# A Mamba-2 block with a mixture of experts on one core: the second head group in a decay bank, LayerNorm statistics one step ahead, SiLUs and gating reordered

## The chip, the cores and the metric

The kernel runs on one core of one Trainium2 chip. The metric is the device time of one execution in microseconds (us). Five engines work side by side and wait for each other through semaphores: TensorE (PE; its weight loads are shown as PEld), VectorE (DVE), ScalarE (ACT), GpSimd (POOL) and SyncE (SP), which here issues the transfers between HBM and SBUF. Matmul results lie in PSUM, in eight banks of 128 x 512 fp32.

## The reference, cut to what matters

The layer is a pre-norm block: a Mamba-2 mixer, then a mixture of experts, each with a residual. The input is 2 sequences of 2048 tokens of 512 numbers.

```python
def mixer(u):                                   # u: layernorm(x)
    zxbcdt = u @ W_in.T                         # 512 -> 1024 z, 1024 x, 64 B, 64 C, 8 dt
    dt = softplus(dt + dt_bias)
    xBC = silu(causal_conv4(xBC) + b_conv)      # per channel, 4 taps
    Y = ssd(x * dt, A * dt, B, C)               # within a chunk, and the carried state
    g = (Y + x * D) * silu(z)                   # 8 heads of 128
    return (g * rsqrt(mean(g*g) + eps) * norm_w) @ W_out.T

x = x + mixer(layernorm(x))
x = x + experts(layernorm(x))                   # 12 experts, top 2, capacity 427
```

## The kernel before, in words

The change touches the mixer alone. The mixer takes the 4096 tokens in 16 blocks of 256 and runs 17 steps. In step n the front half of block n (projection, convolution, SiLU) runs beside the back half of block m = n - 1 (scan, gating, output projection) and the end of block n - 2 (residual, second LayerNorm, expert logits). Each engine has one fixed program, written out by hand as a function `step` per engine; an engine takes its instructions strictly in that order and waits at semaphores. So the order of the calls in `step` is what sets the order of the work.

On TensorE a step has 17 projection pieces (`piece`, line 387: 12 matmuls of 256 columns each, 9 for x, B and C and 8 for z), and between them the back half: `states`, four calls of `heads` (two heads each, lines 542 and 550), four calls of `project` (line 581), transposes, and at the end of the step `squares` (line 566). The next step begins with `dts` (lines 410, 411) and `b_turn` (line 482).

The eight PSUM banks are two each for transposes (TP), projection pieces (IP), decays (LB, banks 4 and 5) and states and head results (YB, banks 6 and 7). `states` of half q fills YB[q]. `carry` of half q on VectorE (line 1116, four instructions) folds YB[q] into the running state, SM for q = 0 and SN for q = 1. `heads` g writes its result to YB[g % 2], so group 1 writes YB[1] and waits for `carry` of half 1, which still reads that bank. `gated` on VectorE (lines 1123 and 1128) reads the result of a head group and multiplies by the SiLU of z; ScalarE then rounds it (`high`, line 762), VectorE takes the rest (`low_part`, line 1133), and `project` needs both. The LB banks hold the decays until ScalarE has taken their exponentials (`decay`, semaphore a_l), and later in the step the output projection.

On VectorE `convs` are the convolution taps (line 1012), `norm1_stats` the statistics of the first LayerNorm (lines 918, 925, 927), `sums` (line 1138) reads what `squares` made. On ScalarE `evac` takes a projection piece out of PSUM, `silu` and `gate_silu` are the SiLUs of x and of z, and `root(0, n)` makes the inverse root for the first LayerNorm. GpSimd makes the decay terms AH, AL (line 334), masks M (line 343), keeps the state (line 350) and adds squares (lines 359 and 361). The input block U is loaded by SP (line 262) once `u_turn` on TensorE has read the block before it; `squares`, the last work of a step on TensorE, stands behind `u_turn` and two `project` calls.

The lines on which the prediction turns, in `heads` and in VectorE's `step`:

```python
                if g < 2:
                    pe.wait_ge(v_s, n * 8 + 4 * g + 4)
                else:
                    pe.wait_ge(v_y, n * 4 + g - 1)
```

```python
                if back:
                    carry(m, c, 1)
                if front and more:
                    norm1_stats(n + 1)
```

Of the kernel before, what the change touches and what calls it, by code (L numbers as in the profile page):

```python
# [23 lines left out]
P = 128  # L24
# [6 lines left out]
BT = 256  # L31
# [57 lines left out]
def mixer(nc, u, w_in, conv_w, conv_b, dt_b, a_log, d_skip, norm_w, w_out, gate, table, out_d, xn_d, TOP, REV, U):  # L89
# [5 lines left out]
    with ctx:  # L95
# [5 lines left out]

        bank = [ctx.enter_context(nc.psum_tensor(f"bank{k}", [P, 512], F32)) for k in range(8)]
        TP, IP, LB, YB = bank[0:2], bank[2:4], bank[4:6], bank[6:8]

        WH, WL = sb("WH", [P, DC, PROJ - HEADS], F32R), sb("WL", [P, DC, PROJ - HEADS], F32R)
        WD = sb("WD", [P, DC, 2 * HEADS], F32R)
# [120 lines left out]
        def known(n):  # L227
            return isinstance(n, int)
# [150 lines left out]
        def _(pe):  # L379
# [149 lines left out]
            def heads(n, b, g):  # L529

                pe.wait_ge(g_m, (n + 1) * 4) if g == 0 else None
                pe.wait_ge(v_cd, (n + 1) * 2) if g == 0 else None
                if g < 2:
                    pe.wait_ge(v_s, n * 8 + 4 * g + 4)
                else:
                    pe.wait_ge(v_y, n * 4 + g - 1)


                def within(first):
                    for k, h in enumerate(pair(g)):  # L540
                        for q in range(Q):
                            mm = nc.tensor.matmul(YB[g % 2][:, k * BT + q * P:k * BT + (q + 1) * P], XD[:, q, h * P:(h + 1) * P], M[:, q, h, :],  # L542
                                                  start=first and k == 0 and q == 0, stop=not first and k == 1 and q == Q - 1)
                    return mm

                def carried(first):
                    for k, h in enumerate(pair(g)):
                        half = slice(64 * (h % 2), 64 * (h % 2) + 64)
                        for q in range(Q):
                            mm = nc.tensor.matmul(YB[g % 2][:, k * BT + q * P:k * BT + (q + 1) * P], S[b][q][half, h // 2, :],  # L550
                                                  CD[half, h // 2, q * P:(q + 1) * P], start=first and k == 0 and q == 0, stop=not first and k == 1 and q == Q - 1)
                    return mm


                if g == 1:
                    carried(True)
                    within(False).then_inc(p_y, 1)
                else:
                    within(True)
                    carried(False).then_inc(p_y, 1)  # L560

            def squares(n, b):
                pe.wait_ge(g_sq, n + 1)
                pe.wait_ge(v_y, n * 4 + 3)
                for q in range(Q):
                    mm = nc.tensor.matmul(YB[0][:, q:q + 1], XC[b][:, pair(0)[0], q * P:(q + 1) * P], ones, start=True, stop=True)
                mm.then_inc(p_ss, 1)

            def project(n, g):

                pe.wait_ge(a_gh, n * 4 + g + 1)
                pe.wait_ge(v_gl, n * 4 + g + 1)
                if g == 0:
                    pe.wait_ge(a_l, n * 4 + 4)
                if known(n) and n == 0 and g == 0:
                    pe.wait_ge(v_wo, HEADS)
                for q in range(Q):
                    t = slice(q * P, (q + 1) * P)
                    for k, h in enumerate(pair(g)):
                        for i, (x, w) in enumerate(((GH, OL), (GL, OH), (GH, OH))):  # L580
                            mm = nc.tensor.matmul(LB[q][:, :], x[g % 2][:, k, t], w[:, h, :], start=g == 0 and k == 0 and i == 0,  # L581
                                                  stop=g == 3 and k == 1 and i == 2)
                mm.then_inc(p_out, 1)
# [79 lines left out]
        def _(act):  # L663
# [100 lines left out]
            def square(n, b, g):  # L764
                act.wait_ge(v_gl, n * 4 + g + 1)
                nc.scalar.activation(XC[b][:, two(g), :], XC[b][:, two(g), :], ACT.Square).then_inc(a_sq, 1)  # L766
# [22 lines left out]
            def step(n, b):  # L789
                front, back, end, more = parts(n, b)  # L790
                m, c = n - 1, 1 - b

                def evacs(*which):
                    if front:
                        for k in which:
                            evac(n, b, k)
                            if known(n) and n == 0 and 2 <= k < 2 + DC:
                                gates_high(k - 2)

                if end:  # L800
                    root(1, n - 2)
                if front:
                    steps(n)
                if back:
                    suffix(m)
                evacs(0)
                if front:
                    soft(n, 0)
                evacs(1)
                if end and front:  # L810
                    root(2, n - 2)
                evacs(2)
                if front:
                    soft(n, 1)
                evacs(3)
                if end and front:
                    norm2(n - 2)
                if back:
                    decay(m, 0)
                    decay(m, 1)  # L820
                if end and front:
                    xn_turned(n - 2)
                evacs(4, 5)
                if not front:
                    exps(0)
                if back:
                    decay(m, 2)
                    decay(m, 3)
                if end and not front:
                    root(2, n - 2)  # L830
                    norm2(n - 2)
                evacs(6, 7, 8)
                if front and more:
                    root(0, n + 1)
                if front:
                    for k in range(7):
                        silu(n, b, k)
                for g in range(4):
                    for k in (2 * g, 2 * g + 1):
                        if front:  # L840
                            gate_silu(n, b, k)
                        if known(n) and n == 0:
                            out_high(k)
                    if front and g == 1:
                        silu(n, b, 7)
                        silu(n, b, 8)
                    if front and more and g == 1:
                        norm1(n + 1)
                    if back:
                        high(m, c, g)  # L850
                        if g:
                            square(m, c, g - 1)
                    if end and not front and g == 2:
                        xn_turned(n - 2)
                if back:
                    square(m, c, 3)
                if front and more:
                    u_high(n + 1)
                if front:
                    nc.scalar.preload_act_table_set(EXP_LN)  # L860
# [22 lines left out]
        def _(dve):  # L883
# [43 lines left out]
                nc.vector.tensor_scalar(RS[k][:, 0, :], mv[:, :, 1], EPS, None, ALU.add).then_inc(v_rs[k], 1)  # L927


            def stage1(n):  # L930
                return n * 4 if known(n) and n <= 1 else n * 8 - 8

            def stage2(n):
                return n * 8 + (12 if not known(n) or n < BLOCKS - 2 else 8 if n == BLOCKS - 2 else 4)

            def norm1_stats(n):
                dve.wait_ge(d_u, (n + 1) * 16)
# [181 lines left out]
            def gated(n, b, g):  # L1119

                dve.wait_ge(p_y, n * 4 + g + 1)
                for k, h in enumerate(pair(g)):
                    op = nc.vector.scalar_tensor_tensor(XC[b][:, h, :], XC[b][:, h, :], DSK[:, h:h + 1], YB[g % 2][:, k * BT:(k + 1) * BT],
                                                        ALU.mult, ALU.add)
                op.then_inc(v_y, 1)
                dve.wait_ge(v_y, n * 4 + g + 1)
                dve.wait_ge(a_piece, n * NC + NX + 2 * g + 2)
                nc.vector.tensor_tensor(XC[b][:, two(g), :], SZ[:, two(g), :], XC[b][:, two(g), :], ALU.mult).then_inc(v_g, 1)
# [29 lines left out]
            def step(n, b):  # L1158
# [3 lines left out]
                def convs(*which):  # L1162
                    if front:
                        conv(n, b, which)
# [36 lines left out]
                    probabilities(0)  # L1201
                if back:
                    carry(m, c, 1)
                if front and more:
                    norm1_stats(n + 1)
                if not front:
                    norm2(n - 2)
                convs(5, 6)
                if back:
                    gated(m, c, 0)  # L1210
                    gated(m, c, 1)
                    low_part(m, c, 0)
                if front and more:
                    norm1(n + 1)
# [22 lines left out]
                    logit(n - 2, b)  # L1237
                if front and more:
                    u_low(n + 1)

            norm1_stats(0)
            norm1(0)
# [501 lines left out]
```

## Time and profile before

| | |
|---|---|
| Median of 3 runs | 1239.3 us (1234.11 to 1241.57) |
| Profiled execution, its own time | 1241.84 us |
| Span of its trace, first to last instruction | 1240.0 us |
| Busy share of the span | PE 88%, PEld 78%, DVE 73%, ACT 47%, POOL 36% |
| Mean granted TensorE clock | 0.918 of full speed |

The profile shows for each engine when it was busy and, ahead of an instruction that waited, how long the engine sat idle and which instruction released it. Times in the rows are us from the start of the span; a start and a duration come first. "x8" means that eight like instructions are drawn together. The mixer takes the first 1031 us, the experts the rest. A matmul's duration is longer than the distance to the next one, since they are pipelined.

### The profile page before, as it was taken

Reading aid. Unit: us, or ns where it says so; the run is one execution under the profiler, and the core shown is the slowest. Engines: PE = TensorE matmul, PEld = TensorE weight load, DVE = VectorE, ACT = ScalarE, POOL = GpSimd, SP = SyncE. Lnnn points to the kernel's source line nnn. Section 1 sums busy time; section 2 is a strip of 40 time slices with the busy share of each in tenths; the row PEclk is TensorE's granted clock in tenths of the full one; section 3 lists DMA queues with packets and bytes.
Section 4 is the critical chain, followed back from the end, with each engine's and each line's share of the span. In section 5 each row is a group of like instructions: output and inputs, shape, how many; then the busy total and the mean of one; then the engine's idle time right before and its main releaser. Section 6 shows DMA issues by size and latency. Waiting matters only on the chain. (4 is left out here: it accounts for less than half of the span.)

```text
span 1240.0 us, 20527 instructions
## 1 busy us (share of the span) xinstructions
PE 1085.5 (88%) x7476; PEld 963.8 (78%) x7476; DVE 910.1 (73%) x2178; ACT 578.1 (47%) x1325; POOL 445.6 (36%) x322
## 2 busy tenths in 40 slices
PE   5799999999999999999999999999999664597840
PEld 5688888898988988888888888989888553475530
DVE  7786969696969696969686868787877668586430
ACT  5644545454545454545454545454454223285430
POOL 2222323232323323231414141414140514777863
PEclk9899999999999999999999999999999685598775
DMA  8100111011111011010101020102010021399875
GB/s 258 35 1 25 44 35 36 35 35 35 35 35 36 35 35 43 27 52 18 54 16 65 5 69 2 69 1 69 1 53 1 35 96 35 110 221 205 160 102 66
DMA packets 42900, 70.89 MB, mean 57 GB/s; under 512 B 7866, under 2 KB 14778, under 8 KB 42786
## 3 DMA queue, kind: packets, MB, share of 16 engines
q1 hardware_dynamic: 33490, 48.17, 11.8%
q0 software_dynamic: 9312, 21.44, 9.3%
q8 instruction: 58, 0.95, 0.3%
q14 instruction: 40, 0.33, 0.1%
HBM read 42.20 MB, written 28.44 MB: 57 GB/s over the span
## 5 line engine op out<-in xcount | busy, mean ns | idle before, releaser
L387 PE MATMUL bank<-uL,WH 128*128 128x256 f32 x1088 | 327.5, 301 | 8.0 <-ACT XC L714 6.1
L387 PE MATMUL bank<-uH,WL 128*128 128x256 f32 x1088 | 310.5, 285 | 0.0
L387 PE MATMUL bank<-uH,WH 128*128 128x256 f32 x1088 | 310.0, 285 | 0.0
L387 PEld LDWEIGHTS bank<-uL,WH 128*128 128x128 f32 x1088 | 210.4, 193 | 24.9 <-ACT XC L714 11.3
L387 PEld LDWEIGHTS bank<-uH,WL 128*128 128x128 f32 x1088 | 210.3, 193 | 1.4
L387 PEld LDWEIGHTS bank<-uH,WH 128*128 128x128 f32 x1088 | 209.9, 193 | 0.0
L1012 DVE SCALAR_TENSOR_TENSOR XC<-RAW,CW,XC 128x256 f32<-128x256 f32 x384 | 181.5, 540 | 0.0
L730 ACT ACTIVATE SZ<-bank 128x256 f32<-128x256 f32 x128 | 47.2, 379 | 194.7 <-PE bank L387 194.7
L706 ACT COPY RAW<-bank 128x256 f32<-128x256 f32 x144 | 54.1, 376 | 179.2 <-DVE XC L1012 89.1
L350 POOL COPY S<-SN 128x512 f32<-128x512 f32 x16 | 9.8, 611 | 306.4 <-PE bank L550 306.4
L334 POOL TENSOR_TENSOR AH<-A1H,TAB 128x1024 fp32r<-128x1024 f32 x31 | 62.0, 2000 | 156.4 <-PE bank L507 143.8
L359 POOL TENSOR_TENSOR XC<-XC 128x512 f32<-128x512 f32 x48 | 62.2, 1297 | 154.6 <-ACT XC L766 152.4
L343 POOL TENSOR_TENSOR M<-M,CBM 128x512 f32<-128x512 f32 x64 | 86.3, 1368 | 63.1 <-ACT M L738 63.1
L581 PE MATMUL bank<-OL,GH 128*128 128x512 f32 x256 | 104.3, 407 | 0.4 <-ACT GH L762 0.4
L581 PE MATMUL bank<-OH,GL 128*128 128x512 f32 x256 | 101.3, 396 | 0.0
L581 PE MATMUL bank<-OH,GH 128*128 128x512 f32 x256 | 101.2, 395 | 0.0
L1133 DVE TENSOR_TENSOR GL<-XC,GH 128x512 fp32r<-128x512 f32 x64 | 44.3, 692 | 77.0 <-ACT GH L762 77.0
L1396 POOL DMA_INDIRECT out<-YS,TO x48 | 75.0, 1563 | 31.9 <-issue 16.3
L1012 DVE SCALAR_TENSOR_TENSOR BC<-RAW,CW,BC 128x256 f32<-128x256 f32 x48 | 81.6, 1701 | 1.1
L542 PE MATMUL bank<-M,XD 128*128 128x128 f32 x512 | 77.6, 300 | 2.3 <-POOL M L343 1.9
L542 PEld LDWEIGHTS bank<-M,XD 128*128 128x128 f32 x512 | 70.4, 210 | 7.4 <-POOL M L343 2.2
L714 ACT ACTIVATE XC<-bank,CB_,CW 128x256 f32<-128x256 f32 x128 | 74.0, 578 | 0.0
(227 smaller groups left out, 2342.8 us busy)
## 6 DMA issues: line engine op xcount, KB each, us to landing
U<-u SPq DMA_DIRECT2D x16, 512.0 KB, 3.7
X<-u SPq DMA_DIRECT2D x16, 512.0 KB, 3.7
out<-X SPq DMA_DIRECT2D x16, 512.0 KB, 2.8
normed<-XN SPq DMA_DIRECT2D x16, 512.0 KB, 2.8
W<-w SPq DMA_DIRECT2D x12, 256.0 KB, 3.6
W<-w SPq DMA_DIRECT2D x24, 128.0 KB, 4.1
XC<-w_in SPq DMA_DIRECT2D x2, 512.0 KB, 6.3
XD<-w_in SPq DMA_DIRECT2D x2, 512.0 KB, 7.9
```

Of the source, the lines that this page charges most:

```text
L334: pool.tensor_tensor(part, src[:, q * HEADS:(q + 1) * HEADS].bitcast(F32).rearrange("p (h o) -> p h o", o=1).to_broadcast([P, HEADS, P]), ...
L343: pool.tensor_tensor(part, part, CBM[:, s // 2, :].rearrange("p (o l) -> p o l", o=1).to_broadcast([P, 4, P]), ALU.mult).then_inc(g_m, 1)
L359: pool.tensor_tensor(XC[b][:, two(0), :], XC[b][:, two(0), :], XC[b][:, two(g), :], ALU.add).then_inc(g_part, 1)
L387: mm = nc.tensor.matmul(out, w[:, c, wcols], x[:, c, ucols], start=k == 0, stop=k == 3 * DC - 1)
L542: mm = nc.tensor.matmul(YB[g % 2][:, k * BT + q * P:k * BT + (q + 1) * P], XD[:, q, h * P:(h + 1) * P], M[:, q, h, :], start=first and k = ...
L581: mm = nc.tensor.matmul(LB[q][:, :], x[g % 2][:, k, t], w[:, h, :], start=g == 0 and k == 0 and i == 0, stop=g == 3 and k == 1 and i == 2)
L706: nc.scalar.copy(RAW[:, ring(c), 3:3 + BT], src).then_inc(a_raw, 1)
L714: nc.scalar.activation(dst, src, ACT.Identity, bias=CB_[:, c:c + 1], scale=CW[:, c, 3:4]).then_inc(a_piece, 1)
L730: nc.scalar.activation(SZ[:, GATE[k], :], IP[(NX + k + 1) % 2][:, 0:BT], ACT.Silu).then_inc(a_piece, 1)
L1012: op = nc.vector.scalar_tensor_tensor(dst, RAW[:, ring(c), k:k + BT], CW[:, c, k:k + 1], dst, ALU.mult, ALU.add)
L1133: nc.vector.tensor_tensor(GL[g % 2][:, :, :], XC[b][:, two(g), :], GH[g % 2][:, :, :].bitcast(F32), ALU.subtract).then_inc(v_gl, 1)
L1396: pool.indirect_dma_start(out_d, bass.IndirectOffsetOnAxis(ap=TO[r][0:WIDTH[q], q:q + 1], axis=0), YS[r][0:WIDTH[q], q, :], None, compute_ ...
```

## The change

Four things are altered, all in the mixer.

1. Head group 1 writes its result to the decay bank LB[0] instead of YB[1], and group 3 to YB[0] instead of YB[1] (`HB`). Group 1 now waits for the last `decay` (a_l) and no longer for `carry` of half 1; group 2, now the first to write YB[1], waits for that `carry`; group 3 waits for `gated` of group 0. `squares`, which writes YB[0], waits for all four `gated`; the first `project`, which writes LB[0], also waits for `gated` of group 1.
2. `norm1_stats` moves from the middle of VectorE's step n - 1 to the end of its step n - 2, behind `u_low`. Block 1 keeps its place in step 0.
3. VectorE gates groups 0 and 1 directly behind `carry`, ahead of the taps `convs(5, 6)`; `low_part` 0 stays behind those taps.
4. ScalarE runs `root(0, n + 1)` behind the evacuation of piece 6 rather than 8, and mixes the first two SiLUs of z in between those of x; SiLUs 5 and 6 come behind `high` 0.

```diff
+        HB = YB[0], LB[0], YB[1], YB[0]
...
-                if g < 2:
-                    pe.wait_ge(v_s, n * 8 + 4 * g + 4)
+                if g == 0:
+                    pe.wait_ge(v_s, n * 8 + 4)
+                elif g == 1:
+                    pe.wait_ge(a_l, n * 4 + 4)
+                elif g == 2:
+                    pe.wait_ge(v_s, n * 8 + 8)
                 else:
-                    pe.wait_ge(v_y, n * 4 + g - 1)
+                    pe.wait_ge(v_y, n * 4 + 1)
...
             def squares(n, b):
                 pe.wait_ge(g_sq, n + 1)
-                pe.wait_ge(v_y, n * 4 + 3)
+                pe.wait_ge(v_y, n * 4 + 4)
...
                 if g == 0:
                     pe.wait_ge(a_l, n * 4 + 4)
+                    pe.wait_ge(v_y, n * 4 + 2)
...
-                evacs(6, 7, 8)
+                evacs(6)
                 if front and more:
                     root(0, n + 1)
+                evacs(7, 8)
                 if front:
-                    for k in range(7):
-                        silu(n, b, k)
+                    silu(n, b, 0)
+                    gate_silu(n, b, 0)
+                    silu(n, b, 1)
+                    silu(n, b, 2)
+                    gate_silu(n, b, 1)
+                    silu(n, b, 3)
+                    silu(n, b, 4)
                 for g in range(4):
                     for k in (2 * g, 2 * g + 1):
-                        if front:
+                        if front and g:
                             gate_silu(n, b, k)
...
+                    if front and g == 0:
+                        silu(n, b, 5)
+                        silu(n, b, 6)
...
                 if back:
                     carry(m, c, 1)
-                if front and more:
-                    norm1_stats(n + 1)
+                if n == 0:
+                    norm1_stats(1)
                 if not front:
                     norm2(n - 2)
-                convs(5, 6)
                 if back:
                     gated(m, c, 0)
                     gated(m, c, 1)
+                convs(5, 6)
+                if back:
                     low_part(m, c, 0)
...
                 if front and more:
                     u_low(n + 1)
+                if n + 2 < BLOCKS:
+                    norm1_stats(n + 2)
```

Where the diff reads `YB[g % 2]` in `heads` and `gated`, it now reads `HB[g]`; `stage1` and `stage2` count the same semaphore for the new order.

TensorE in a middle step, head groups 0 and 1, before (M and XD are the part within a chunk, CD with S0 and SM the carried part; the names in brackets are semaphores):

```order
L542 MATMUL bank6<-M,XD 128x128 [waits v_s,v_cd,g_m]
L542 MATMUL bank6<-M,XD 128x128 x3
L550 MATMUL bank6<-CD,S0 128x128
L550 MATMUL bank6<-CD,SM 128x128
L550 MATMUL bank6<-CD,S0 128x128
L550 MATMUL bank6<-CD,SM 128x128
L550 MATMUL bank7<-CD,S0 128x128 [waits v_s]
L550 MATMUL bank7<-CD,SM 128x128
```

and the same place in the changed program:

```order
L549 MATMUL bank6<-M,XD 128x128 [waits v_s,v_cd,g_m]
L549 MATMUL bank6<-M,XD 128x128 x3
L557 MATMUL bank6<-CD,S0 128x128
L557 MATMUL bank6<-CD,SM 128x128
L557 MATMUL bank6<-CD,S0 128x128
L557 MATMUL bank6<-CD,SM 128x128
L557 MATMUL bank4<-CD,S0 128x128 [waits a_l]
L557 MATMUL bank4<-CD,SM 128x128
```

The order of the matmuls is the same; the bank and the semaphore of group 1 are others.

VectorE in the middle of a step, from the `carry` of half 1 (SN) on, before (BN_STATS to RS<-MV are `norm1_stats`, RAW and TAIL belong to `convs`, the rows with DSK and SZ to `gated`, GL to `low_part`):

```order
L1116 SCALAR_TENSOR_TENSOR SN<-SM,ECE,bank 128x128 x3
L918 BN_STATS ST<-U 128x6 [waits d_u]
L918 BN_STATS ST<-U 128x6
L925 BN_AGGR MV<-ST 128x2 [waits v_st] x2
L927 TENSOR_SCALAR RS<-MV 128x2 [waits v_st]
L1002 COPY RAW<-TAIL 128x2x3 [waits a_raw]
L1004 COPY TAIL<-RAW 128x6 [waits v_ct]
L1012 SCALAR_TENSOR_TENSOR XC<-RAW,CW,XC 128x256 [waits a_piece] x2
L1012 SCALAR_TENSOR_TENSOR XC<-RAW,CW,XC 128x256 [waits v_ct] x4
L1123 SCALAR_TENSOR_TENSOR XC<-XC,DSK,bank 128x256 [waits p_y]
L1123 SCALAR_TENSOR_TENSOR XC<-XC,DSK,bank 128x256
L1128 TENSOR_TENSOR XC<-SZ,XC 128x2x256 [waits a_piece,v_y]
```

and now:

```order
L1135 SCALAR_TENSOR_TENSOR SN<-SM,ECE,bank 128x128 x3
L1142 SCALAR_TENSOR_TENSOR XC<-XC,DSK,bank 128x256 [waits p_y]
L1142 SCALAR_TENSOR_TENSOR XC<-XC,DSK,bank 128x256
L1147 TENSOR_TENSOR XC<-SZ,XC 128x2x256 [waits a_piece,v_y]
L1142 SCALAR_TENSOR_TENSOR XC<-XC,DSK,bank 128x256 [waits p_y]
L1142 SCALAR_TENSOR_TENSOR XC<-XC,DSK,bank 128x256
L1147 TENSOR_TENSOR XC<-SZ,XC 128x2x256 [waits a_piece,v_y]
L1021 COPY RAW<-TAIL 128x2x3 [waits a_raw]
L1023 COPY TAIL<-RAW 128x6 [waits v_ct]
L1031 SCALAR_TENSOR_TENSOR XC<-RAW,CW,XC 128x256 [waits a_piece] x2
L1031 SCALAR_TENSOR_TENSOR XC<-RAW,CW,XC 128x256 [waits v_ct] x4
L1152 TENSOR_TENSOR GL<-XC,GH 128x512 [waits p_out,a_gh]
```

The five instructions of the statistics have left this place, and both gated groups stand ahead of the taps.

VectorE at the end of a step and the beginning of the next (uL is `u_low`, RS<-bank is `sums`), before:

```order
L948 TENSOR_TENSOR uL<-bank,uH 128x512 [waits a_uh,p_piece]
L948 TENSOR_TENSOR uL<-bank,uH 128x512 [waits a_uh]
L1138 TENSOR_SCALAR RS<-bank 128x2 [waits p_ss]
L905 TENSOR_TENSOR RS<-RS 128x2 [waits a_rs1]
L907 TENSOR_TENSOR RS<-RS 128x2 [waits v_rs1]
```

and now:

```order
L967 TENSOR_TENSOR uL<-bank,uH 128x512 [waits a_uh,p_piece]
L967 TENSOR_TENSOR uL<-bank,uH 128x512 [waits a_uh]
L935 BN_STATS ST<-U 128x6 [waits d_u]
L935 BN_STATS ST<-U 128x6
L942 BN_AGGR MV<-ST 128x2 [waits v_st] x2
L944 TENSOR_SCALAR RS<-MV 128x2 [waits v_st]
L1157 TENSOR_SCALAR RS<-bank 128x2 [waits p_ss]
L922 TENSOR_TENSOR RS<-RS 128x2 [waits a_rs1]
```

The statistics, with their wait for the loaded block (d_u), now stand ahead of `sums` on VectorE.

## Rows read from the trace of the kernel before

**Rows 1.** The page: busy tenths of TensorE and its granted clock, in 40 slices.

```profile
PE   5799999999999999999999999999999664597840
PEclk9899999999999999999999999999999685598775
```

**Rows 2.** Waits of TensorE: whom it waited for, us in total, times, longest.

```profile
PE bank L550 <- DVE SN L1116: 15.4, 15, 1.0
...
PE bank L387 <- ACT SZ L730: 1.7, 1, 1.7
```

**Rows 3.** Windows, one per step, from one `squares` to the next.

```profile
core 0: us, PE busy (x) PEld busy (x) DVE busy (x) ACT busy (x) POOL busy (x), PEclk, DMA share, GB/s
117.88:178.93 61.05, 60.01 (x437) 54.57 (x436) 48.10 (x119) 29.84 (x70) 18.25 (x14) 0.97 0.10 35
...
362.07:421.91 59.84, 58.73 (x438) 53.16 (x437) 48.11 (x119) 30.04 (x70) 18.26 (x14) 1.00 0.10 36
...
785.76:846.77 61.01, 60.00 (x438) 54.66 (x437) 48.09 (x119) 29.83 (x70) 18.26 (x14) 0.97 0.11 36
```

**Rows 4.** Windows, the same columns: the stretch behind the wait in one step.

```profile
511.68:514.95 3.27, 3.27 (x18) 3.27 (x17) 3.24 (x9) 3.20 (x8) 0.00 (x0) 0.52 0.00 0
```

**Rows 5.** Timeline of TensorE around head groups 0 and 1 (start, duration, instruction).

```profile
506.38 1.06 PE L542 MATMUL bank<-M,XD 128*128 128x128 f32 x8
...
508.14 0.38 PE L550 MATMUL bank<-CD,SM 64*128 64x128 f32 x2
509.56 0.48 PE L550 MATMUL bank<-CD,S 64*128 64x128 f32 x2 [1.03 <-DVE SN L1116]
```

**Rows 6.** Timeline of VectorE in the middle of the same step.

```profile
508.39 1.11 DVE L1116 SCALAR_TENSOR_TENSOR SN<-SM,ECE,bank 128x128 f32<-128x128 f32 x4
509.42 1.27 DVE L918 BATCH_NORM_STATS2 ST<-U 128x6 f32<-128x512 f32 x2
...
511.41 2.46 DVE L1012 SCALAR_TENSOR_TENSOR XC<-RAW,CW,XC 128x256 f32<-128x256 f32 x6
513.79 0.86 DVE L1123 SCALAR_TENSOR_TENSOR XC<-XC,DSK,bank 128x256 f32<-128x256 f32 x2
514.68 0.69 DVE L1128 TENSOR_TENSOR XC<-SZ,XC 128x512 f32<-128x512 f32 x1
```

**Rows 7.** Timeline of ScalarE in the same step.

```profile
511.26 0.20 ACT L669 ACTIVATE RS<-RS 128x2 f32<-128x2 f32 x1 [1.53 <-DVE RS L927]
...
514.20 1.94 ACT L724 ACTIVATE XC<-XC 128x256 f32<-128x256 f32 x6
...
521.25 0.39 ACT L730 ACTIVATE SZ<-bank 128x256 f32<-128x256 f32 x1 [1.04 <-PE bank L387]
```

**Rows 8.** Timeline of all engines at the second turning of x in the same step.

```profile
530.60 1.28 DVE L1028 TENSOR_TENSOR XD<-bank,DT 128x512 f32<-128x512 f32 x2
...
532.55 0.71 PE L449 MATMUL bank<-TAB,XC 128*128 128x128 f32 x5
```

**Rows 9.** The tile U, from 100 to 850 us: its 13 loads.

```profile
DMA to landing us min/median/max: 3.6/3.7/3.8
```

**Rows 10.** Timeline of all engines where one step ends and the next begins.

```profile
537.33 0.37 SPq L262 DMA_DIRECT2D U<-u  x1
...
541.47 1.90 POOL L334 TENSOR_TENSOR AH<-A1H,TAB 128x1024 fp32r<-128x1024 f32 x1
...
543.29 0.16 DVE L1138 TENSOR_SCALAR RS<-bank 128x2 f32<-128x2 f32 x1 [2.67 <-PE bank L566]
543.33 1.90 POOL L334 TENSOR_TENSOR AL<-A1L,TAB 128x1024 fp32r<-128x1024 f32 x1
...
544.05 0.38 PE L482 MATMUL bank<-TAB,BC 128*128 128x128 f32 x2
```

**Rows 11.** Timeline of all engines in the last step: statistics beside work of GpSimd.

```profile
979.12 2.85 POOL L343 TENSOR_TENSOR M<-M,CBM 128x512 f32<-128x512 f32 x2 [6.89 <-ACT M L738]
...
979.53 1.28 DVE L918 BATCH_NORM_STATS2 ST6b<-X 128x6 f32<-128x512 f32 x2
...
981.17 0.83 DVE L927 TENSOR_SCALAR RS<-MVb 128x2 f32<-128x2 f32 x1
```

More of the change, by code:

```diff
@@ L541, in within @@
                         for q in range(Q):
-                            mm = nc.tensor.matmul(YB[g % 2][:, k * BT + q * P:k * BT + (q + 1) * P], XD[:, q, h * P:(h + 1) * P], M[:, q, h, :],
+                            mm = nc.tensor.matmul(HB[g][:, k * BT + q * P:k * BT + (q + 1) * P], XD[:, q, h * P:(h + 1) * P], M[:, q, h, :],
                                                   start=first and k == 0 and q == 0, stop=not first and k == 1 and q == Q - 1)
@@ L549, in carried @@
                         for q in range(Q):
-                            mm = nc.tensor.matmul(YB[g % 2][:, k * BT + q * P:k * BT + (q + 1) * P], S[b][q][half, h // 2, :],
+                            mm = nc.tensor.matmul(HB[g][:, k * BT + q * P:k * BT + (q + 1) * P], S[b][q][half, h // 2, :],
                                                   CD[half, h // 2, q * P:(q + 1) * P], start=first and k == 0 and q == 0, stop=not first and k == 1 and q == Q - 1)
@@ L930, in stage1 @@
             def stage1(n):
-                return n * 4 if known(n) and n <= 1 else n * 8 - 8
+                return 4 * n + 4 * max(0, n - 3)
             def stage2(n):
-                return n * 8 + (12 if not known(n) or n < BLOCKS - 2 else 8 if n == BLOCKS - 2 else 4)
+                return 4 * min(n + 4, BLOCKS) + 4 * n
             def norm1_stats(n):
@@ L1122, in gated @@
                 for k, h in enumerate(pair(g)):
-                    op = nc.vector.scalar_tensor_tensor(XC[b][:, h, :], XC[b][:, h, :], DSK[:, h:h + 1], YB[g % 2][:, k * BT:(k + 1) * BT],
+                    op = nc.vector.scalar_tensor_tensor(XC[b][:, h, :], XC[b][:, h, :], DSK[:, h:h + 1], HB[g][:, k * BT:(k + 1) * BT],
                                                         ALU.mult, ALU.add)
```

## The prediction

> **What bounds the kernel now.** I read the page first. TensorE is busy nine tenths or more in almost every slice of the mixer, while the mixer's other engines are not [rows 1], so a step is as long as TensorE's work plus its holes. The second view is the list of TensorE's waits: one line carries nearly all of what the steady steps lose. The first matmul of head group 1 (line 550) waits for the last instruction of `carry` on VectorE (SN, line 1116), 15 times, 1.03 us each, 15.4 us [rows 2]. The third view is a window per step. There the steps fall into two kinds: of the 14 steps from 117.88 to 965.19 us nine last 61.01 to 61.08 us at a mean granted clock of 0.97, the rest (apart from the last, 58.61 us, which has less work) last 59.81 to 59.84 us at 1.00 [rows 3]. So a low stretch costs 61.04 - 59.82 = 1.22 us, and there are nine. The fourth view tells where the low stretch lies: in the step from 481.72 us the 3.27 us that begin 2 us behind the wait run at 0.52, that is at 1.2 GHz in place of 2.4 GHz [rows 4]. The timeline of TensorE shows the wait itself: group 0 runs from 506.38 to 508.5, then nothing until 509.56 [rows 5]. The timeline of VectorE shows why: `carry` runs from 508.39 to 509.50, because it stands behind taps [rows 6].
>
> **The change part by part.**
>
> *Bank of group 1.* The operands of group 1 (state, SM, M, XD) are those that group 0 has already waited for; only the bank was late. LB[0] is free when ScalarE has taken the last decay, which group 0 also needed by way of M. So the 1.03 us go: 15 x 1.03 = 15.4 us. The order of the matmuls is unchanged and none is added. I take the whole wait as gain.
>
> *The low clock.* Nine low stretches, each right behind the wait, each 1.22 us: 9 x 1.22 = 11.0 us. What speaks for their going with the wait is that the other stretches of a steady step have no hole and stay at 1.00. What speaks against it is that five of the steps have the same wait and no low stretch. The bounds are 0 and 11.0; I take 11.0, since without a hole TensorE does the same in every stretch of the step. The Trainium skill, TensorE: Matmul & The Clock Gate, section on HAM oscillation, ties the drop to idle gaps longer than this one; by that alone the nine stretches would not come from the wait, and would stay. The sum would then be 15.4 us. The nine stretches behind nine waits disagree with so strict a reading.
>
> *Groups 2 and 3.* Group 2 now waits for `carry` of half 1, done at 509.50; it stands behind two pieces, and a piece takes 1.04 + 0.39 = 1.43 us by the rhythm in which ScalarE is fed [rows 7]. With group 1 at 508.5 to 510.6 (2.1 us like group 0) group 2 comes at 513.5: 4 us to spare. Group 3 waits for `gated` 0, later still. Nothing is lost.
>
> *VectorE's middle.* The statistics go (1.8 us, from 509.42 to the release of ScalarE at 511.26 [rows 6, 7]), the two gated groups come in front of the taps: each 0.86 + 0.69, about 1.6 us. Behind `carry`, `gated` 0 starts at 509.5 (group 0 is done), `gated` 1 at 511.0 (group 1 is done at 510.6), and the taps 5 and 6 at 512.6 instead of 511.1, ending at 515.3. `low_part` 0 is done at 516.0, before at 517.9. The first `project`, behind two pieces, group 2 and two more pieces, comes at 510.6 + 4 x 1.43 + 2.1 = 518.4. It waits for nothing: 2.4 us to spare.
>
> *ScalarE.* Before, it stood idle 1.53 us for the statistics ahead of the SiLUs [rows 7]; now the root runs in an earlier hole and the SiLUs start at 509.7. The first x SiLU came 2.9 us behind the root's start (the root itself is 2 x 0.20 of it), so now the first SiLU of z runs at about 509.7 + 2.5 = 512.2, when its piece is done (510.6 + 1.43). TensorE wants that bank back only for its third piece of z, at 515.6. SiLUs 5 and 6 wait for the taps until 515.3, SiLUs 7 and 8 are over by 520.5, and the turning of x comes at 526.3. Nothing is lost. From the sixth z piece on, the chain (ScalarE, `low_part` 2, the scaling of x) hangs on TensorE as before, and its margin of 0.67 us (531.88 to 532.55) stays [rows 8].
>
> *Statistics at the end of a step.* This is the part that can bite, for behind them on VectorE stands `sums`, and `b_turn` waits for it. The load of U is issued at 537.33, when `u_turn` is done, and lands 3.6 to 3.8 us later, at 541.0 [rows 9, 10]. No row of before has statistics beside AH, so I bound them by the last step: there the two BN_STATS ran at their own 0.64 us each beside GpSimd's M, while the closing TENSOR_SCALAR took 0.83 us and ended with GpSimd's instruction at 982.0 [rows 11]. So here: BN_STATS and the aggregation from 541.0 to 542.6, then the TENSOR_SCALAR held by AH until 543.4 (or done at 542.8 if it is not held). `sums` would start at 543.45 instead of 543.29, and end at 543.6; `b_turn` starts at 544.05 [rows 10]. Cost nothing, with 0.4 us to spare; the cover is `dts`, eight matmuls that run meanwhile.
>
> *Step 0.* The root of block 1 now stands ahead of evacuations 7 and 8 and waits for statistics that are still in the old place: up to 1.8 us later for TensorE, once. In return the 1.7 us that a z piece waited there for a SiLU [rows 2] goes. I take 0 (ends -1.7 and +1.8).
>
> Sum against the profiled execution's own time: 1241.84 - 15.4 - 11.0 = 1215.4 us. That execution lies 2.5 us above the median of the runs, 1239.3. If the other runs were faster because they had two low stretches fewer, they gain less and all meet at 1215; if the difference lies in the experts, the median becomes 1212.9. I say 1214.
>
> **The rivals.**
>
> *The low stretches stay.* Then 15.4 us is all: 1226.4 from the profiled execution, 1223.9 from the median. For it: the five steps with the wait and without the drop. Against it: no low stretch lies anywhere else in a steady step.
>
> *The wait only moves.* The likeliest new place is the first `project`: `low_part` 0 now stands behind taps that stand behind two gated groups, and if those end 2.4 us later than I reckon, TensorE waits there. One microsecond of it per step, with its low stretches, gives the time of before, 1239. Against it: every duration in that chain has a row, and only group 1 itself is new in its timing.
>
> *Slower: `sums` comes late.* If the closing TENSOR_SCALAR is not ready before AL starts at 543.33, it is held until AL ends at 545.23 [rows 10], `sums` ends at 545.5, and TensorE waits 1.5 us at `b_turn`. The load must land 0.7 us later than now for that. Over the 13 step ends that have statistics it gives back 13 x 1.5 = 19.5 us, and a low stretch in all 13, 15.9 in place of 11.0: 1241.84 - 15.4 + 19.5 + 4.9 = 1251 us. If the BN_STATS are held too, each by one GpSimd instruction, `sums` ends at 546.2, the wait is 2.1 us and the time 1259. It decides from 0.8 us per step on, where with the low stretch it eats all that the change gives (26.4 / 13 = 2.03, less 1.22). For it: a margin of 0.4 us, and a tiny instruction of VectorE did take 0.83 us in place of 0.17 beside GpSimd. Against it: the landing varies by 0.2 us only, and BN_STATS ran unhindered [rows 9, 11]. The Trainium skill, SBUF — State Buffer, section Who interferes with whom, says that the shared port pair is held for a whole instruction by whichever engine came first, which is the mechanism of this rival; the 0.83 us agree.
>
> **How the numbers follow.** Forecast 0.74, low stretches stay (wholly or half) 0.13, the wait moves 0.05, `sums` late 0.08. The range must leave out no more than 2 in 10: from 1207 (1212.9 less the 1.7 us of step 0 and the 4 us that runs scatter) to 1229 (the first rival's 1226.4 with 2.5 us of scatter); it leaves out the last two cases and a little of the first. About 1% of the time, 12 us, is what a measurement of this kernel can tell from no change. Faster by more than that means below 1226.9: the forecast and 0.08 of the first rival, 0.82. Within 1%: the rest of the first rival, the second, and a little of the third, 0.11. Slower: 0.07.
>
> **What would show it.** In the profile of after: no wait of TensorE at the carried matmuls of group 1; steady steps of 59.82 - 1.03 = 58.8 us, all at a clock of 1.00; ScalarE's root waiting for nothing; statistics starting 3.7 us behind the issue of U, and their TENSOR_SCALAR ending with AH at 543.4 on the scale of before; no wait of `b_turn` for `sums`. The prediction is wrong if steps show 0.97 without a wait (first rival), if `project` waits for `low_part` (second), or `b_turn` for `sums` (third).

## The result, and the profile after

The changed kernel takes 1201.28 us in the median of four runs (1196.85 to 1204.91), the kernel before 1240.43 us on the same chip (1234.11 to 1242.13). The ratio is 0.9698, 95% interval 0.9653 to 0.9744: 39 us less, where 25 were forecast. The time lies below the range.

The profiled execution of after has a time of 1196.85 us and a span of 1195.1 us, at a mean granted clock of 0.936 (before 0.918). The page's busy tenths of TensorE and its clock, in 40 slices, which answer to [rows 1]:

```profile
PE   5699999999999999999999999999999663597830
PEclk9899999999999999999999999999999875598775
```

The waits of TensorE, which answer to [rows 2]:

```profile
PE bank L388 <- ACT XC L722: 9.7, 4, 5.3
...
PE bank L483 <- DVE RS L1157: 0.3, 1, 0.3
```

The line of head group 1 is gone, and nothing with 14 or 15 times has come in its place. Of the 9.7 us, 8.1 lie in step 0 and 1.6, as before, in step 1. Windows, one per step, which answer to [rows 3] and have the same columns:

```profile
117.50:175.38 57.88, 57.85 (x438) 52.69 (x437) 48.54 (x121) 30.14 (x70) 18.26 (x14) 1.00 0.11 37
```

All 13 full steps last 57.88 to 57.91 us, at a clock of 1.00; the last, with less work, 57.06. TensorE is idle for 0.03 us of a step. Before, the full steps were of two kinds, 59.82 and 61.04 us on average.

TensorE's timeline around head groups 0 and 1, to be laid beside [rows 5]:

```profile
431.64 1.06 PE L549 MATMUL bank<-M,XD 128*128 128x128 f32 x8
432.63 0.48 PE L557 MATMUL bank<-CD,S 64*128 64x128 f32 x2
432.96 0.38 PE L557 MATMUL bank<-CD,SM 64*128 64x128 f32 x2
433.18 0.49 PE L557 MATMUL bank<-CD,S 64*128 64x128 f32 x4
433.40 0.49 PE L557 MATMUL bank<-CD,SM 64*128 64x128 f32 x4
433.73 0.38 PE L557 MATMUL bank<-CD,S 64*128 64x128 f32 x2
...
434.27 1.16 PE L549 MATMUL bank<-M,XD 128*128 128x128 f32 x8
```

The 16 carried matmuls of both groups (`L557`) now take 434.27 - 432.63 = 1.64 us to the next instruction. The eight in the middle, the last four of group 0 and the first four of group 1, need 433.73 - 433.18 = 0.55 us: they run two at a time.

The middle of the step on VectorE and ScalarE, which answers to [rows 6, 7]; in brackets an idle time and what ended it:

```profile
433.64 1.11 DVE L1135 SCALAR_TENSOR_TENSOR SN<-SM,ECE,bank 128x128 f32<-128x128 f32 x4
434.68 0.86 DVE L1142 SCALAR_TENSOR_TENSOR XC<-XC,DSK,bank 128x256 f32<-128x256 f32 x2
...
437.96 2.46 DVE L1031 SCALAR_TENSOR_TENSOR XC<-RAW,CW,XC 128x256 f32<-128x256 f32 x6
440.34 0.68 DVE L1152 TENSOR_TENSOR GL<-XC,GH 128x512 fp32r<-128x512 f32 x1
```

```profile
437.49 0.36 ACT L738 ACTIVATE SZ<-bank 128x256 f32<-128x256 f32 x1
...
440.06 0.81 ACT L732 ACTIVATE XC<-XC 128x256 f32<-128x256 f32 x2 [0.21 <-DVE XC L1031]
```

`carry` still ends after the start of group 1 (434.75 against about 433.2), but nobody on TensorE waits for it. Where ScalarE waited 1.53 us for the statistics there is no wait.

The end of the step, all engines, which answers to [rows 10]:

```profile
459.47 0.37 SPq L263 DMA_DIRECT2D U<-u  x1
...
463.28 1.29 DVE L935 BATCH_NORM_STATS2 ST<-U 128x6 f32<-128x512 f32 x2 [0.53 <-DMA U<-u]
...
463.61 1.90 POOL L335 TENSOR_TENSOR AH<-A1H,TAB 128x1024 fp32r<-128x1024 f32 x1
...
464.92 0.61 DVE L944 TENSOR_SCALAR RS<-MV 128x2 f32<-128x2 f32 x1
...
465.45 0.15 DVE L1157 TENSOR_SCALAR RS<-bank 128x2 f32<-128x2 f32 x1
...
466.19 0.38 PE L483 MATMUL bank<-TAB,BC 128*128 128x128 f32 x2
```

The statistics begin 3.8 us behind the issue of U, their two BN_STATS run at their own 0.64 us each beside AH, the closing TENSOR_SCALAR is held until AH ends (465.51), `sums` follows, and `b_turn` waits for nothing.

**Where the time came from.** The 14 steps behind the first `squares` took 965.19 - 117.88 = 847.3 us before and 927.24 - 117.50 = 809.7 us after: 37.6 us. The way to the first `squares` gives 0.4, and what lies behind the last of these steps 274.8 - 267.8 = 7.0. I do not count those 7.0 to the change, which is argued and not shown: in the nine profiles of the experiments this stretch takes 267.7 to 270.6 us, 269.4 in e1, which has the time of before, and before's one profile ran it at a mean clock of 0.71 where after had 0.73. With 37.6 us off the median of before, 1240.4, one comes to 1202.8, where 1201.3 was measured.

### The profile page after: what moved, and what is told of

Same layout as the page of the kernel before. It is cut to its first block and busy times, and to the rows that moved or that the text cites. A ratio compares the mean times of both kernels' runs of the same rounds, so it can differ in the third digit from the quotient of the medians.

```text
span 1195.1 us, 20542 instructions
## 1 busy us (share of the span) xinstructions
PE 1056.7 (88%) x7476; PEld 940.9 (79%) x7476; DVE 917.3 (77%) x2178; ACT 580.8 (49%) x1325; POOL 442.6 (37%) x322
## 5 line engine op out<-in xcount | busy, mean ns | idle before, releaser
L388 PE MATMUL bank<-uL,WH 128*128 128x256 f32 x1088 | 324.1, 298 | 10.1 <-ACT XC L722 9.7
L388 PEld LDWEIGHTS bank<-uL,WH 128*128 128x128 f32 x1088 | 206.9, 190 | 26.8 <-ACT XC L722 11.6
L388 PEld LDWEIGHTS bank<-uH,WL 128*128 128x128 f32 x1088 | 207.1, 190 | 1.4
L388 PEld LDWEIGHTS bank<-uH,WH 128*128 128x128 f32 x1088 | 207.0, 190 | 0.0
L335 POOL TENSOR_TENSOR AH<-A1H,TAB 128x1024 fp32r<-128x1024 f32 x31 | 59.1, 1908 | 157.5 <-PE bank L508 144.9
L549 PE MATMUL bank<-M,XD 128*128 128x128 f32 x512 | 69.1, 278 | 1.8 <-POOL M L344 1.8
L549 PEld LDWEIGHTS bank<-M,XD 128*128 128x128 f32 x512 | 63.5, 191 | 5.5 <-POOL M L344 2.0
```

What stands on the lines that cost most here:

```text
L335: pool.tensor_tensor(part, src[:, q * HEADS:(q + 1) * HEADS].bitcast(F32).rearrange("p (h o) -> p h o", o=1).to_broadcast([P, HEADS, P]), ...
L388: mm = nc.tensor.matmul(out, w[:, c, wcols], x[:, c, ucols], start=k == 0, stop=k == 3 * DC - 1)
L549: mm = nc.tensor.matmul(HB[g][:, k * BT + q * P:k * BT + (q + 1) * P], XD[:, q, h * P:(h + 1) * P], M[:, q, h, :], start=first and k == 0 ...
```

## The experiments

Each run changes the kernel after, save where it says before. Step lengths are from `squares` to `squares`. Ratios are against the kernel before on the same chip.

**The wait put back** (run e1_wait_back). Nothing else is altered; the bank stays LB[0].

```diff
                 elif g == 1:
                     pe.wait_ge(a_l, n * 4 + 4)
+                    pe.wait_ge(v_s, n * 8 + 8)
```

> The changed kernel with one wait added: head group 1, which still writes the decay bank, again waits for the last instruction of carry, as it did before. All other parts of the change stay. Theory A (the wait and what hangs on it): the two kernels' TensorE sequences differ in a steady step only around this wait. It is worth 1.19 us from start to start (1.30 in place of 0.11) rather than the 1.03 shown as idle; another 0.42 us comes because the carried matmuls of groups 0 and 1 use opposite halves of the array and run side by side when they follow each other; and the low clock comes with it. Steps of 57.90 + 1.6 = 59.5 us, some of them 60.8 with a mean clock of 0.97; time about 1201 + 24 + 6 to 15 = 1231 to 1241 us. Theory B (the other edits bring much of it): group 2's wait for the gating, ScalarE's idle time and the statistics are gone without the bank too, so only the 1.03 us come back: steps of 58.9, time near 1217.

Measured: 1242.31 us, ratio 1.0036 (1.0009 to 1.0063). The waits of TensorE, and windows of two steps:

```profile
PE bank L558 <- DVE SN L1136: 16.7, 15, 1.1
```

```profile
180.39:241.50 61.11, 60.00 (x437) 54.59 (x436) 48.86 (x120) 30.13 (x70) 18.25 (x14) 0.97 0.11 36
424.81:484.39 59.58, 58.44 (x437) 53.11 (x436) 48.77 (x120) 30.12 (x70) 18.28 (x14) 1.00 0.10 37
```

One wait, shown as 1.1 us, gives back the whole gain: 59.58 - 57.90 = 1.7 us in steps at full clock, and 3.2 us in the others, of which there are 11 in 14. So the whole gain hangs on this wait: with it in place the other three parts bring nothing, and a step pays far more for it than the profile shows as idle.

**A wait half as long** (e2_short_wait): group 1 waits for two of the four instructions of `carry`.

```diff
+                    pe.wait_ge(v_s, n * 8 + 6)
```

> The changed kernel with a shorter wait added: head group 1 waits for the second of the four instructions of carry's half 1 (the run with the whole wait: 1.10 us idle, start to start 1.39, steps of 59.58 or 61.1, ten of the fourteen with low clock). The second instruction ends about 0.55 us earlier. Theory A: idle 0.55 us, start to start about 0.85, steps of 57.90 + 0.75 + 0.3 = 58.95 us without low clock. If a hole of half the length still brings the low clock as often, the time is about 1230; if it brings it never, 1217.

Measured: 1221.39 us, ratio 0.9873 (0.9827 to 0.9919).

```profile
PE bank L558 <- DVE SN L1136: 8.9, 15, 0.6
```

```profile
355.21:415.80 60.59, 59.99 (x437) 54.69 (x436) 48.76 (x120) 30.09 (x70) 18.24 (x14) 0.97 0.10 36
415.80:474.83 59.03, 58.41 (x438) 53.12 (x437) 48.81 (x120) 30.12 (x70) 18.25 (x14) 1.00 0.10 37
```

0.6 us shown as idle cost 59.03 - 57.90 = 1.13 us, and a low stretch 1.56 us more, now in 4 of 14 steps. Cost and low clock both fall with the length of the hole. By these two lengths the cost would not fall to nothing: 1.13 - 0.6 and 1.68 - 1.12 both leave about half a microsecond that hangs on there being a wait at this place at all.

**Groups 0 and 1 on the same rows** (e3_same_half). In the changed kernel group 0 is heads 0 and 2, group 1 heads 1 and 3. The state of a head has 64 rows; even heads lie in one half of the 128 rows, odd heads in the other. Here group 1 is heads 4 and 6, so that both groups use one half. The function that picks the heads on the other engines is changed in the same way.

```diff
-            first = 4 * (g // 2) + g % 2
+            first = 4 * (g % 2) + g // 2
```

> The changed kernel with the heads grouped otherwise: (0,2), (4,6), (1,3), (5,7) in place of (0,2), (1,3), (4,6), (5,7), so that groups 0 and 1 both use the upper half of the array for their carried part. Same instructions, same waits, same result. Theory A (side by side in opposite halves): the overlap between groups 0 and 1 goes, 0.42 us per step: steps of 58.3 us without any wait and without a low clock, 6 us in all, about 1207. Rival C (the 0.42 us were the restart behind the wait and have nothing to do with the halves): steps stay at 57.90, time 1201.

Measured: 1209.68 us, ratio 0.9759 (0.971 to 0.9809); steps 58.20 to 58.25 us, no wait, no low clock in them. TensorE's timeline:

```profile
440.69 0.38 PE L557 MATMUL bank<-CD,S 64*128 64x128 f32 x2
...
441.14 0.38 PE L557 MATMUL bank<-CD,S 64*128 64x128 f32 x2
...
441.58 0.38 PE L557 MATMUL bank<-CD,S 64*128 64x128 f32 x2
```

The same eight in the middle take 441.58 - 440.69 = 0.89 us in place of 0.55, and the step grows by 0.31. So two groups on opposite halves, one straight behind the other, save a third of a microsecond; the old wait kept them apart. The Trainium skill, TensorEngine Tiling (Array Packing), section Key Properties, says that different tiles of the array can load and multiply in parallel; the 0.55 us agree. In time the run lies some 8 us above after, of which 14 x 0.31 = 4.3 are this; in its profile the first `squares` also came at 123.4 us in place of 117.5, with a stretch from 63.7 to 77.2 us at a clock of 0.50 that after ran at 1.00.

**Groups 2 and 3 together as well** (e4_groups_2_3_together). Group 3 is called straight behind group 2, and its carried part comes first, as in group 1.

```diff
                     heads(m, c, 2)
+                    heads(m, c, 3)
...
-                    heads(m, c, 3)
...
-                if g == 1:
+                if g % 2 == 1:
                     carried(True)
```

> The changed kernel with head group 3 moved directly behind group 2, its carried part first, as group 1 stands behind group 0. Theory A: the carried matmuls of groups 2 and 3 lie in opposite halves and run side by side, 0.4 us, and one change between full-height and half-height matmuls falls away, 0.2 to 0.3 us: steps of 57.2 us, 15 x 0.7 = 10 us less, about 1191. Rival C (no running side by side): only the change of height falls away, steps of 57.6, about 1197. Rival D: group 3 now waits for something (gating of group 0), steps of 58 or more with a wait of TensorE at group 3.

Measured: 1190.34 us, ratio 0.9614 (0.9566 to 0.9662); steps 57.15 to 57.22 us, 0.7 less than after. TensorE's timeline shows the second place with pairs:

```profile
378.08 0.48 PE L557 MATMUL bank<-CD,S 64*128 64x128 f32 x2
378.41 0.38 PE L557 MATMUL bank<-CD,SM 64*128 64x128 f32 x2
378.63 0.49 PE L557 MATMUL bank<-CD,S 64*128 64x128 f32 x4
...
379.72 1.16 PE L549 MATMUL bank<-M,XD 128*128 128x128 f32 x8
```

Again 16 in 1.64 us, where after took 1.08 for each of the two groups by itself (439.13 to 440.21 and 446.97 to 448.05 on its timeline), and two changes between 128 and 64 rows fewer. That is 0.52 of the 0.7 us; where the rest lies was not followed. At such a change the first pair needs 0.32 to 0.33 us where the next needs 0.22 (378.08, 378.41, 378.63). The same section of the Trainium skill says that a change of the tiling drains the engine; the extra 0.1 us agrees. It does not single that cause out: behind the hole of before, with 64 rows on both sides, the first pair took 0.32 as well.

**The bank alone** (e5_bank_only): on the kernel before, `HB` and its semaphores, and nothing of the rest.

```diff
+        HB = YB[0], LB[0], YB[1], YB[0]
```

> The kernel before with the bank of groups 1 and 3 changed and the semaphores that go with it, and nothing else: statistics, gating and SiLUs in the old order. Theory A: the wait for carry is gone (1.6 us per step), but TensorE now comes to the third z piece about 0.8 us before ScalarE has emptied its bank, since the first z SiLU stands behind seven SiLUs of x: a wait of 0.5 to 1.5 us per step at the pieces (for SZ), with or without low clock: steps of 58.5 to 60.5 us, time 1210 to 1232. Rival E (the other edits do nothing): steps of 57.90 and 1201 us.

Measured: 1232.59 us, ratio 0.9949 (0.9925 to 0.9974); steps 59.38 or 60.89 us, nine of 13 of the long kind. ScalarE and then TensorE in one step:

```profile
327.18 0.20 ACT L675 ACTIVATE RS<-RS 128x2 f32<-128x2 f32 x1 [1.53 <-DVE RS L933]
...
330.12 1.93 ACT L730 ACTIVATE XC<-XC 128x256 f32<-128x256 f32 x6
331.96 0.63 ACT L736 ACTIVATE SZ<-bank 128x256 f32<-128x256 f32 x2
```

```profile
332.37 0.39 PE L388 MATMUL bank<-uL,WH 128*128 128x256 f32 x1 [1.42 <-ACT SZ L736]
```

TensorE comes earlier, ScalarE does not: it still stands for the statistics, and the third piece of z waits 1.42 us for a bank. The wait has moved, and the bank alone is worth half a per cent.

**The old order on ScalarE** (e6_old_scalar_order): part 4 of the change undone.

```diff
-                evacs(6)
+                evacs(6, 7, 8)
                 if front and more:
                     root(0, n + 1)
-                evacs(7, 8)
```

The SiLUs also stand as before, all seven of x ahead of those of z.

> The changed kernel with ScalarE's order as before: evacuations 6 to 8, root, SiLUs of x 0 to 6, then those of z. Bank, statistics and gating stay changed. In the trace of the changed kernel the taps 5 and 6 end at 440.34, so with the old order the first SiLU of z would begin at about 441.0 and end at 441.35, while TensorE wants its bank for the third z piece at 440.2. Theory A (the order of the SiLUs covers the gain): a wait of 1.1 to 1.4 us per step for SZ, steps of 59.1 to 59.3 us and some 1.2 to 1.5 more with a low clock: 1220 to 1233 us. Rival F (ScalarE has time to spare, its order does not matter): steps of 57.90, 1201.

Measured: 1214.56 us, ratio 0.9817 (0.9767 to 0.9867); steps 58.87 to 58.91 us, all at a clock of 1.00. ScalarE, then TensorE:

```profile
388.50 0.81 ACT L732 ACTIVATE XC<-XC 128x256 f32<-128x256 f32 x2 [0.93 <-DVE XC L1022]
389.21 0.64 ACT L738 ACTIVATE SZ<-bank 128x256 f32<-128x256 f32 x2
```

```profile
389.63 0.39 PE L388 MATMUL bank<-uL,WH 128*128 128x256 f32 x1 [0.93 <-ACT SZ L738]
```

The SiLUs 5 and 6 wait for the taps that now stand behind the gated groups, and the SiLUs of z stand behind them. The wait was expected. The low clock that should have come with it was not there, and the time lies below the 1220 to 1233 us expected.

**Gating behind the taps** (e7_gated_behind_taps): part 3 undone.

```diff
-                if back:
-                    gated(m, c, 0)
-                    gated(m, c, 1)
                 convs(5, 6)
                 if back:
+                    gated(m, c, 0)
+                    gated(m, c, 1)
                     low_part(m, c, 0)
```

> The changed kernel with the gating of groups 0 and 1 behind the taps 5 and 6 again. Counted from the trace of the changed kernel: carry ends at 434.75, taps at 437.6, gating 0 at 439.1, gating 1 at 440.7, low_part 0 at 441.4. The first SiLU of z (needs gating 0) ends at 439.45, wanted at 440.2; the first project wants low_part 0 at 443.15. Theory G (this part alone is needless once the statistics have left): steps of 57.90, time as the changed kernel, 1201. Rival H (each part is needed): a wait for SZ or GL, 0.5 to 1.5 us per step, 1210 or more.

Measured: 1198.64 us, ratio 0.9684 (0.9636 to 0.9731); steps 57.89 to 57.95 us, no wait. This part does nothing for the steps once the statistics have gone. Whether part 4 could then go too was not tried.

**The statistics back in the middle** (e8_stats_in_middle): part 2 undone, with the root behind the evacuation of piece 8.

```diff
-                if n == 0:
-                    norm1_stats(1)
+                if front and more:
+                    norm1_stats(n + 1)
...
-                if n + 2 < BLOCKS:
-                    norm1_stats(n + 2)
```

> The changed kernel with the statistics of the first LayerNorm in their old place in the middle of VectorE's step, and the root on ScalarE behind the evacuations 7 and 8 (it must follow the statistics, or the evacuations would wait for them). Bank, gating ahead of the taps and order of the SiLUs stay changed. Counted from the trace of the changed kernel: statistics 434.7 to 436.4, gating 0 to 438.0, gating 1 to 439.5, taps to 442.2, low_part 0 to 442.9, wanted by project at 443.15; root at 436.5, first SiLU of z at 439.5 to 439.9, wanted at 440.2. Theory G (with the gating ahead of the taps, the statistics need not move): steps of 57.90 to 58.1 us, 1201 to 1205. Rival H (each part is needed): waits of TensorE for SZ or GL of 0.5 us and more per step, with low clock 1215 or more.

Measured: 1215.37 us, ratio 0.983 (0.9781 to 0.9878); steps 59.13 to 59.17 us, at a clock of 1.00. VectorE, GpSimd and TensorE at the second turning of x, and `low_part` 2 (GL) in the same place of after:

```profile
401.97 1.29 POOL L360 TENSOR_TENSOR XC<-XC 128x512 f32<-128x512 f32 x1 [3.88 <-ACT XC L774]
402.02 1.80 DVE L1151 TENSOR_TENSOR GL<-XC,GH 128x512 fp32r<-128x512 f32 x1
403.74 1.28 DVE L1046 TENSOR_TENSOR XD<-bank,DT 128x512 f32<-128x512 f32 x2
...
405.07 0.66 PE L450 MATMUL bank<-TAB,XC 128*128 128x128 f32 x4 [1.02 <-DVE XD L1046]
```

```profile
452.13 0.69 DVE L1152 TENSOR_TENSOR GL<-XC,GH 128x512 fp32r<-128x512 f32 x1 [0.64 <-ACT GH L770]
```

The wait is there in each of the 13 full steps, but neither theory had its place: VectorE is late to the scaling of x, where [rows 8] left a margin of 0.67 us. What makes it late is `low_part` 2, which starts 0.05 us behind GpSimd's addition of squares and takes 1.80 us in each of these steps. In the steady steps of every other run it takes 0.7, in after 0.69 us, starting 0.64 us ahead of that addition (452.77). An estimate from these rows: with 0.69 us the scaling would have ended at 403.9, and TensorE came at 404.05. So statistics and root in the middle cost 59.15 - 57.90 = 1.25 us a step, by making VectorE meet GpSimd; by this estimate the time that they take would not have reached TensorE by itself.

**A faster version** (e10_groups_and_root): e4, and the root of step 0 behind the evacuation of piece 8.

```diff
-                if front and more:
+                if front and more and n:
                     root(0, n + 1)
                 evacs(7, 8)
+                if n == 0:
+                    root(0, 1)
```

> The run with groups 2 and 3 together (steps of 57.18 us, 1190.3 us), and in step 0 alone the root behind the evacuations 7 and 8. In the changed kernel TensorE waits 5.26 us there at the first z piece, before 1.99 us; the changed kernel is 2.4 us behind the old one at 45 us and 1.5 us at 60 us. Theory A: 1.5 to 2.4 us less than that run, 1188. Rival (the SiLUs of z hold it up anyway): the same time, 1190.

Measured: 1186.75 us, ratio 0.9552 (0.9534 to 0.9569). Steps as in e4; the wait in step 0 falls, on TensorE's timeline, from 5.3 us to

```profile
36.33 0.36 PE L388 MATMUL bank<-uL,WH 128*128 128x256 f32 x1 [2.01 <-ACT XC L722]
```

and step 1 begins at 57.04 us, in e4 at 60.44. The first `squares` comes at 116.23 us, in e4 at 117.23; in step 1 e10 ran from 57.7 to 64.3 us at a clock of 0.50, e4 all through at 1.00. The interval of the ratio touches that of e4, so that it is faster than after is shown, that it is faster than e4 is not.

## Why the prediction was wrong in size, by its own steps

- **Bank of group 1: 15 x 1.03 = 15.4 us.** This is the term that failed, by its size. The mechanism holds: the wait is gone, no other took its place, and e1 brings the time of before back. But "I take the whole wait as gain" took the idle time of [rows 5] for its price, and the range had no bound for a hole that costs more than that. From the start of the carried matmuls to the next instruction it was 510.64 - 507.37 = 3.27 us in the step at 482, and is 1.64: 1.63 us. Of these, 1.03 are the idle time shown. Idle time is counted from the end of the last matmul, 0.27 us after its start, where the next would have started 0.11 after it: 0.16. The first pair behind the hole took 509.88 - 509.56 = 0.32 in place of 0.22: 0.10. And 0.34 is the pairing of e3, 0.89 against 0.55 us. The sum is 1.63. The rows of the kernel before for this, TensorE's timeline in the same step as [rows 5]:

```profile
507.37 0.48 PE L550 MATMUL bank<-CD,S 64*128 64x128 f32 x2
...
509.88 0.38 PE L550 MATMUL bank<-CD,SM 64*128 64x128 f32 x2
...
510.64 1.39 PE L542 MATMUL bank<-M,XD 128*128 128x128 f32 x8
```

- **Steps of 58.8 us.** They are 57.90. Besides the 0.60 just named, steps at full clock gave 0.29 more. Before, group 2 started 0.35 us behind the start of the last matmul of its piece, after the change 0.12. That is a small wait of group 2 for `gated` 0, which reads the bank until 395.00, too short for the list of waits, and 0.23 of the 0.29; where the other 0.06 lies was not followed. The step on groups 2 and 3 looked only for a loss. VectorE's and TensorE's timelines in a step of before at full clock, then TensorE's in one of after:

```profile
394.14 0.86 DVE L1123 SCALAR_TENSOR_TENSOR XC<-XC,DSK,bank 128x256 f32<-128x256 f32 x2
```

```profile
394.71 0.28 PE L387 MATMUL bank<-uH,WH 128*128 128x256 f32 x1
395.06 0.49 PE L542 MATMUL bank<-M,XD 128*128 128x128 f32 x2
```

```profile
438.02 0.28 PE L388 MATMUL bank<-uH,WH 128*128 128x256 f32 x1
438.14 0.38 PE L549 MATMUL bank<-M,XD 128*128 128x128 f32 x2
```

- **The low clock: 9 x 1.22 = 11.0 us.** All nine stretches went with the wait, and e1 brought 11 back. The price was a little low: 61.03 - 57.90 = 3.13 us went in such a step, 1.63 of it the matmuls, so about 1.5 with the low clock, since the small wait of group 2 lay under it. The rival by which the low stretches stay fell. The Trainium skill, TensorE: Matmul & The Clock Gate, section on HAM oscillation, on which its strict reading rested, ties the drop to longer idle gaps than these of about 1 us, nine of which had a low stretch behind them; the measurement decides.
- **VectorE's middle and ScalarE.** Nothing was lost, as reckoned: taps end at 440.4, `low_part` 0 at 441.0, and `project` has no steady wait. The rival of a moved wait is real for the parts alone (e5, e6, e8), not for the four together.
- **Statistics at the end of a step.** As forecast in each point: landing after 3.8 us, the TENSOR_SCALAR ending with AH, `b_turn` unhindered. The rival of late `sums` fell.
- **Step 0: nothing.** The root waits there: 5.3 us at a piece of z, in place of 2.0. Step 1 begins at 60.13 in place of 57.61 us, 2.5 us later, though the 1.7 us at a z piece [rows 2] are gone: outside the +1.8 that I gave. That the first `squares` still comes 0.4 us earlier is luck for this term: in step 1 the first wait of group 1 is gone, and before ran there from 57.5 to 60.8 us at a clock of 0.50, after all of step 1 at 1.00. By e10, step 1 can begin 3.4 us earlier.

By the steps: 14 x 1.03 + 11.0 = 25.4 us were forecast for those that gave 37.6. What was measured adds up to 37.5: 14 x 1.63 = 22.8 for the wait with what hangs on it, 9 x 1.5 = 13.5 for the low clock, and 4 x 0.29 = 1.2 for group 2 in the full steps without a low stretch.

## What to carry to other kernels

A hole on TensorE can cost more than the idle time that a profile shows. Against the 57.90 us of after it was 0.5 to 0.6 us more between head groups 0 and 1 (e1, e2; 0.60 by the sum above), 0.2 at the turning of x (e8), and under 0.1 at the third piece of z (e6: 58.89 - 57.90 = 0.99 for 0.93). So read it as the distance between starts, across the hole and over the matmuls on both sides of it, and compare with the same work where there is no hole. Matmuls on 64 rows of opposite halves that stand one straight behind the other run in pairs, so a wait between them also takes the pairs apart; look for places where two such groups can be put together. When a wait is taken away, follow each other engine to the same point of the step, since the bank alone only moved the wait to the next one that was late. An engine that is late may also meet another: in e8 one instruction of VectorE took 1.80 in place of 0.69 us beside GpSimd, and that was the wait.

## What was not expected of the hardware

The low clock does not follow from the length of a hole alone. The counts are of one profile each. Behind head group 0, a hole shown as 0.6 us was followed by a low stretch in 4 of 14 steps (e2), 1.03 us in 9 of 14 (before), 1.1 us in 11 of 14 (e1). At the third piece of z, 1.42 us brought 9 of 13 (e5), but 0.93 us none (e6), and 1.02 us at the turning of x none (e8). The Trainium skill, TensorE: Matmul & The Clock Gate, section A second HAM failure mode: psum-queue depth-cycling, says that frequent short idles between groups of matmuls can make the clock swing; the 4, 9 and 11 steps agree, e6 and e8 do not. What distinguishes the places stays open. A low stretch cost 1.2 to 1.6 us in every run that had one.
